# Local attention with resident keys and queries in patch order, and constants of three stages loaded in order of use

**Trace summary.** The page is one execution under the profiler, slowest core; times in us unless marked ns, Lnnn a source line. Parts: engine busy times, 40 slices in busy tenths (PEclk is TensorE's granted clock), DMA queues, the critical chain, the costliest instruction groups (busy, mean ns, idle before and its releaser), DMA issues. The chain is left out here.

```text
span 5054.4 us, 111111 instructions
## 1 busy us (share of the span) xinstructions
PE 4617.2 (91%) x42376; PEld 3103.1 (61%) x42376; DVE 3894.2 (77%) x7484; ACT 3937.8 (78%) x4967; POOL 618.5 (12%) x680
## 2 busy tenths in 40 slices
PE   7777769586999999999999999999999999978996
PEld 4455556352666666666666666666666666655664
DVE  7666745494888888888888888888888888867667
ACT  4355534253999999999999999999999999964452
POOL 3233323251000000000000000000000000001110
PEclk9888889797999999999999999999999999999998
DMA  6666623378999999999999999999999999961112
GB/s 189 195 155 157 160 92 111 106 252 256 341 358 360 352 357 359 339 350 357 352 359 363 351 343 357 353 352 357 364 339 352 361 347 339 340 237 46 41 33 67
DMA packets 530843, 1376.89 MB, mean 272 GB/s; under 512 B 49281, under 2 KB 253953, under 8 KB 525249
## 3 DMA queue, kind: packets, MB, share of 16 engines
q1 hardware_dynamic: 520064, 1357.88, 77.9%
q0 software_dynamic: 8192, 8.40, 0.5%
q10 hardware_dynamic: 2112, 4.19, 0.2%
HBM read 720.11 MB, written 650.18 MB: 271 GB/s over the span
## 5 line engine op out<-in xcount | busy, mean ns | idle before, releaser
L2126 DVE TENSOR_TENSOR f_lo<-f_t_ps,f_hi 128x512 f16<-128x512 f32 x2048 | 1319.7, 686 | 362.3 <-ACT f_hi L2170 308.1
L2176 ACT ACTIVATE f_s<-f_s,f_neg_max 128x1024 f32<-128x1024 f32 x1024 | 1171.7, 1144 | 1.3 <-DVE f_neg_max L2119 1.3
L2068 PE MATMUL f_t_ps<-f_id,f_s 128*128 128x128 f32 x8192 | 1122.8, 280 | 9.4 <-DVE f_lo L2126 9.4
L2164 ACT ACTIVATE f_g<-f_g_ps 128x1024 f32<-128x1024 f32 x1024 | 1050.1, 1025 | 96.8 <-PE f_g_ps L2023 56.4
L2068 PEld LDWEIGHTS f_t_ps<-f_id,f_s 128*128 128x128 f32 x8192 | 874.8, 141 | 377.0 <-issue 299.1
L2170 ACT ACTIVATE f_hi<-f_t_ps 128x1024 f16<-128x1024 f32 x1024 | 1050.1, 1025 | 13.6 <-PE f_t_ps L2068 12.8
L2112 DVE CUSTOM_DVE_ANT_0 f_s<-f_s_ps,f_s,f_run_max 128x1024 f32<-128x1024 f32 x768 | 979.7, 1276 | 25.2 <-PE f_s_ps L2058 12.7
L2016 PE MATMUL f_g_ps<-f_p,f_qv 128*128 128x512 f16 (+1 forms) x2240 | 618.1, 365 | 39.2 <-DMA f_qh<-q_tab 31.7
L2080 PE MATMUL f_o_ps<-f_v,f_hi 128*128 128x129 f16 x8192 | 650.8, 221 | 0.4 <-ACT f_hi L2170 0.4
L2050 PE MATMUL f_s_ps<-f_k,f_qc 128*128 128x512 f16 x2048 | 611.9, 380 | 19.5 <-DVE f_run_max L2112 18.6
L2080 PEld LDWEIGHTS f_o_ps<-f_v,f_hi 128*128 128x128 f16 x8192 | 563.4, 98 | 12.1 <-ACT f_hi L2170 0.5
(11 more groups left out here) (225 smaller groups left out, 5877.1 us busy)
## 6 DMA issues: line engine op xcount, KB each, us to landing
f_s<-g_tab SPq DMA_DIRECT2D x1024, 512.0 KB, 5.9
g_tab<-f_g SPq DMA_DIRECT2D x768, 512.0 KB, 4.8
g_tab<-f_g SPq DMA_DIRECT2D x256, 576.0 KB, 4.5
win_k<-qk_t SPq DMA_DIRECT2D x64, 448.0 KB, 10.1
qk_t<-qkv_qk_o SPq DMA_DIRECT2D x32, 512.0 KB, 4.5
q_tab<-tab_qo SPq DMA_DIRECT2D x16, 1024.0 KB, 4.5
win_v<-v_rows SPq DMA_DIRECT2D x128, 110.0 KB
v_tab<-tab_vo SPq DMA_DIRECT2D x16, 516.0 KB
```

The source lines that it names most:

```text
L2068: tr = nc.tensor.transpose(t_ps[:, k, :], s_sb[:, n % RING, k * P:(k + 1) * P], id_sb[:])
L2126: nc.vector.tensor_tensor(lo_sb[:, n % 2, ks], t_ps[:, ks], hi_sb[:, n % 2, ks], ALU.subtract).then_inc(lo_half, 1)
L2164: nc.scalar.activation(g_sb[:, c * CH:(c + 1) * CH], g_ps[:], ACT.Copy).then_inc(g_copied, 1)
L2176: nc.scalar.activation(s_sb[:, n % RING], s_sb[:, n % RING], ACT.Exp, bias=neg_max[:, t % 2:t % 2 + 1], scale=sc).then_inc(exped, 1)
```

**Old kernel.**

- time, median of 3 runs: 5066.53 us (5065.58 to 5067.83)
- time of the profiled execution: 5056.13 us
- its span: 5054.4 us
- busy over the span: PE 4617.2 (91%), DVE 3894.2 (77%), ACT 3937.8 (78%), POOL 618.5 us (12%)
- transfers: 1376.89 MB, mean 272 GB/s
- local attention, 240 to 640 us: 59 of 64 patch stores issued, DMA engines 68% busy, 157 GB/s
- local attention, first and last use of its probabilities: between 200 and 250 us, between 650 and 700 us
- loads of keys in 240 to 640 us: 60 issues of 448.0 KB, 10.4 us median to landing
- loads of queries in 240 to 640 us: 30 issues of 256.0 KB, 7.1 us
- final stage, PE's first wait for constants: 17.8 us

**Task.**

```python
def _L0(x):
    h = rope2d(rmsnorm(x, norm1_w))
    x = x + neighborhood_attn(h, w_qkv, w_proj, b_proj)      # k = 7, head dim 64
    x = x + geglu(rmsnorm(x, norm2_w), ff1_w, ff1_b, ff2_w, ff2_b)
    return x

def neighborhood_attn(x, w_qkv, w_proj, b_proj):
    qkv = x @ w_qkv
    ...
    logits = jnp.einsum('bxynd,bxynkd->bxynk', qh, kn) * scale
    attn = jax.nn.softmax(logits, axis=-1)
    out = jnp.einsum('bxynk,bxynkd->bxynd', attn, vn).reshape(B, H, W, C)
    return out @ w_proj + b_proj

t = _to_tokens(_L0(x))
t = t + _L1_attn(_ln_t(t), ...)   # q, k, v, relative positions, softmax, Wout
t = t + _L1_ffn(_ln_t(t), ...)    # top half of the tokens by a router, gelu
```

**Modification.** In the QKV stage queries are written to memory in patch order, and the scale of the fp16 halves moves from the two copies out of PSUM into the row norm. In local attention each band's new 8 rows of keys are loaded once, high half in partitions 0 to 63 and low half in 64 to 127, and stay for the whole image; the queries are loaded twice over as high and low tiles, in three buffers and already in patch order, so that GpSimd's copies are gone. SyncE issues the values (8 buffers in place of 4), ScalarE the keys, GpSimd the queries and the stores. VectorE handles a step's low part ahead of the patch's end. Three stages (`layer0_mlp_phase`, `tables_phase`, `ffn_phase`) load their constants in the order of their use, with a semaphore for each group of them. In the tables stage the centring moves from VectorE to ScalarE, and the variance's scale and offset are computed with the offset taken from a tile. The flash stage is as it was.

```diff
--- before.py
+++ after.py
@@ -245,10 +257,12 @@
                 act.wait_ge(qk_made, made(t))
 
                 act.wait_ge(stored[par], 48 * (i + 1))
-                nc.scalar.activation(qk_o[:, par, 0], qk_ps[:], ACT.Copy, scale=Q_SCALE).then_inc(qk_hi, 1)
+                for c in range(2):
+                    nc.scalar.activation(in_patches(qk_o[:, par, 0, c]), by_patch(qk_ps[:, c]), ACT.Copy)
+                nc.scalar.activation(qk_o[:, par, 0, 2:4], qk_ps[:, 2:4], ACT.Copy).then_inc(qk_hi, 1)
                 act.wait_ge(v_made, made(t))
-                nc.scalar.activation(v_o[:, par, :, :, 0], v_ps[:].rearrange("p k (h d) -> p k h d", h=NH), ACT.Copy,
-                                     scale=V_SCALE).then_inc(v_hi, 1)
+                nc.scalar.activation(v_o[:, par, :, :, 0], v_ps[:].rearrange("p k (h d) -> p k h d", h=NH), ACT.Copy
+                                     ).then_inc(v_hi, 1)
 
             norm(0, 0, 0)
...
@@ -263,7 +277,8 @@
 
             def rotate(t, i, par):
                 dve.wait_ge(squared, made(t))
-                nc.vector.tensor_scalar(ms[:, par], ss[:, par], 1.0 / C, 1e-6, ALU.mult, ALU.add).then_inc(meaned, 1)
+                nc.vector.tensor_scalar(ms[:, par], ss[:, par], 1.0 / C / ROW_UP ** 2, 1e-6 / ROW_UP ** 2,
+                                        ALU.mult, ALU.add).then_inc(meaned, 1)
                 dve.wait_ge(rooted, made(t))
                 nc.vector.reciprocal(rs[:, par], sd[:, par]).then_inc(inverted, 1)
...
@@ -295,12 +310,14 @@
                     rotate(t + 2, i + 1, par)
 
                 dve.wait_ge(qk_hi, made(t))
-                nc.vector.scalar_tensor_tensor(out=qk_o[:, par, 1], in0=qk_ps[:], scalar=Q_SCALE, in1=qk_o[:, par, 0],
-                                               op0=ALU.mult, op1=ALU.subtract).then_inc(qk_lo, 1)
+                for c in range(2):
+                    nc.vector.tensor_tensor(in_patches(qk_o[:, par, 1, c]), by_patch(qk_ps[:, c]),
+                                            in_patches(qk_o[:, par, 0, c]), ALU.subtract)
+                nc.vector.tensor_tensor(qk_o[:, par, 1, 2:4], qk_ps[:, 2:4], qk_o[:, par, 0, 2:4], ALU.subtract
+                                        ).then_inc(qk_lo, 1)
...
@@ -379,7 +396,10 @@
     NK = KEY_Y * KEY_X
     CUTS = ((0, 5), (5, 10), (10, 14))
     EXP_SCALE = HD ** -0.5 / SCORE_SCALE
-    VB = 4
+    VB = 8
+    QB = 3
+    GROUP = WIN_Y * cols
+    groups = batches * bands
 
     def place_of(u):
...
@@ -405,9 +425,8 @@
         mask_sb = m.sb("mask", [P, 9, NK], F16)
         ident = m.sb("id", [P, P])
         id_big = m.sb("id_big", [P, P], F16)
-        q_raw = m.sb("q_raw", [P, 2, NH, WIN_Y * cols], F16)
-        q_sb = m.sb("q", [P, 2, NH, across, P], F16)
-        k_sb = m.sb("k", [P, 2, 2, NH, KEY_Y * cols], F16)
+        q_sb = m.sb("q", [P, QB, 2, NH, across, P], F16)
+        k_sb = m.sb("k", [P, batches, NH, rows_ * cols], F16)
         v_sb = m.sb("v", [P, VB, 3, NH * 2 * HD], F16)
         mx = m.sb("mx", [P, 2, 2])
...
@@ -435,25 +454,25 @@
         ctx.callback(m.clear_semaphores)
         block = ctx.enter_context(nc.Block())
 
+        hi, lo = (qk_t[a].rearrange("(a h d) t -> a d h t", a=2, h=NH) for a in range(2))
+
+        def load_queries(eng, g):
+            t0 = g * GROUP
+            if g >= QB:
+                eng.wait_ge(scored, per_band * (g - QB + 1))
+            for part, src in ((0, hi), (1, lo)):
+                for half in range(2):
+                    eng.dma_start(q_sb[half * HD:(half + 1) * HD, g % QB, part].rearrange("p h c t -> p h (c t)"),
+                                  src[0][:, :, t0:t0 + GROUP]).then_inc(q_in[g % QB] if g else q_first, 16)
+
+        def load_keys(eng, g):
+            b, t0 = g // bands, (g % bands) * GROUP
+            for half, src in ((0, hi), (1, lo)):
+                eng.dma_start(k_sb[half * HD:(half + 1) * HD, b, :, t0:t0 + GROUP],
+                              src[1][:, :, g * GROUP:(g + 1) * GROUP]).then_inc(k_in[g], 16)
+
         @block.sync
         def _(sp):
-            def load_band(g):
-                b, y, _ = place_of(g * across)
-                par = g % 2
-                if g >= 2:
-                    sp.wait_ge(scored, per_band * (g - 1))
-                t0 = b * rows_ * cols + y * WIN_Y * cols
-                k0 = b * rows_ * cols + top_of(y) * cols
-                hi, lo = (qk_t[a].rearrange("(a h d) t -> a d h t", a=2, h=NH) for a in range(2))
-                if g >= 2:
-                    sp.wait_ge(q_placed, NH * (g - 1))
-                sp.dma_start(q_raw[0:HD, par], hi[0][:, :, t0:t0 + WIN_Y * cols]).then_inc(q_in[par], 16)
-                sp.dma_start(q_raw[HD:P, par], lo[0][:, :, t0:t0 + WIN_Y * cols]).then_inc(q_in[par], 16)
-                for part, src in ((0, hi), (1, lo)):
-                    for half in range(2):
-                        sp.dma_start(k_sb[half * HD:(half + 1) * HD, par, part], src[1][:, :, k0:k0 + KEY_Y * cols]
-                                     ).then_inc(k_in[par], 16)
-
             def load_values(u):
                 b, y, x = place_of(u)
                 if u >= VB:
@@ -463,27 +482,11 @@
                     sp.dma_start(v_sb[0:(r1 - r0) * KEY_X, u % VB, c], patch(v, row, (r1 - r0, KEY_X))
                                  ).then_inc(v_in[u % VB], 16)
 
-            def store(u):
-                b, y, x = place_of(u)
-                sp.wait_ge(out_made, u + 1)
-                row = b * rows_ * cols + y * WIN_Y * cols + x * WIN_X
-                sp.dma_start(patch(ctx_out, row, (WIN_Y, WIN_X)), o_sb[:, u % 2].rearrange("p h d -> p (h d)")
-                             ).then_inc(stored[u % 2], 16)
-
-            load_band(0)
             sp.dma_start(ident[:], identity).then_inc(const_in, 16)
+            load_queries(sp, 0)
             sp.dma_start(mask_sb[:], masks).then_inc(const_in, 16)
-            for u in range(VB):
+            for u in range(units):
                 load_values(u)
-            load_band(1)
-            for u in range(units):
-                if u % across == 2 and u // across + 2 < units // across:
-                    load_band(u // across + 2)
-                store(u)
-                if u + VB < units:
-                    load_values(u + VB)
-            for p in range(2):
-                sp.wait_ge(stored[p], 16 * (units // 2))
 
         @block.tensor
         def _(pe):
@@ -491,8 +494,14 @@
                 u = n // 2
                 g, (b, y, x) = u // across, place_of(u)
                 if n % per_band == 0:
-                    pe.wait_ge(q_placed, NH * (g + 1))
-                    pe.wait_ge(k_in[g % 2], 64 * (g // 2 + 1))
+                    if g == 0:
+                        pe.wait_ge(q_first, 64)
+                    else:
+                        pe.wait_ge(q_in[g % QB], 64 * (g // QB + (g % QB > 0)))
+                    if y == 0:
+                        pe.wait_ge(k_in[g], 32)
+                    if y + 1 < bands:
+                        pe.wait_ge(k_in[g + 1], 32)
                 if n >= 2:
                     pe.wait_ge(exped, 2 * (n - 2) + 2)
                 kind = 3 * kind_of(y, bands) + kind_of(x, across)
@@ -500,10 +509,11 @@
                     h = 2 * (n % 2) + a
                     to = s_ps[:, n % 2, a, 0:NK]
                     nc.tensor.matmul(to, id_big[:], mask_sb[:, kind], start=True, stop=False)
+                    k = k_sb[:, b, h].rearrange("p (y x) -> p y x", x=cols)[:, top_of(y):top_of(y) + KEY_Y,
+                                                                            left_of(x):left_of(x) + KEY_X]
                     for part in range(2):
-                        k = k_sb[:, g % 2, part, h].rearrange("p (y x) -> p y x", x=cols)[:, :, left_of(x):left_of(x) + KEY_X]
-                        mm = nc.tensor.matmul(to.rearrange("p (y x) -> p y x", x=KEY_X), q_sb[:, g % 2, h, x], k, start=False,
-                                              stop=(part == 1))
+                        mm = nc.tensor.matmul(to.rearrange("p (y x) -> p y x", x=KEY_X), q_sb[:, g % QB, part, h, x], k,
+                                              start=False, stop=(part == 1))
                 mm.then_inc(scored, 1)
 
             def turn(n):
@@ -576,10 +586,10 @@
             for n in range(-2, N + 1):
                 if n + 2 < N:
                     find_max(n + 2)
+                if 0 <= n < N:
+                    low_part(n)
                 if n >= 2 and n % 2 == 0:
                     finish(n // 2 - 1)
-                if 0 <= n < N:
-                    low_part(n)
 
         @block.scalar
...
@@ -603,6 +613,8 @@
                     nc.scalar.activation(pt[0:5 * KEY_X, n % 2, 0, a], t_ps[0:5 * KEY_X, a, 0:3 * P], ACT.Copy
                                          ).then_inc(pt_hi, 1)
 
+            for g in range(3):
+                load_keys(act, g)
             act.wait_ge(const_in, 32)
```

(213 more changed lines are left out.)

28 lines of the change are left out of this document (9 added, 19 removed).

**Outcome.** Faster: a run takes 2.4% less time than it did.

The changed kernel takes 4950.36 us (median of 4 runs, 4944.38 to 4956.73) against 5067.18 us for the kernel before (4 runs): a ratio of 0.9764, 95% interval 0.9751 to 0.9777, or 117 us less. The profiled execution took 4956.73 us and spans 4954.9 us. Before it was 5056.13 and 5054.4 us, 11 us under that kernel's median, so the two traces differ by only 99.5 us.

What follows compares the result with a forecast made beforehand. No engine is full in local attention, where input stalls cost time; DVE, then PE, bounds the tables stage's steady part. 108 + 10 + 20 + 12 + 17 - 3 = 164 us less gives 4902 us, range 4855 to 4955.

Steps and rivals of the forecast that it cites:

- I expect 5.1 us a patch: 64 x 1.7 is about 108 us less: Local attention: fewer key bytes and values on their own queue cut input stalls, from 6.8 to 5.1 us a patch, 108 us.
- PE bounds it then: about 17 us less: Tables stage's steady part: centring and most of the four-element operation's time leave DVE, PE then bounds it, 17 us less.
- The starts: Waits for constants shrink at stage starts: MLP some 10 us less, tables about 20, final about 12.
- The QKV stage: QKV stage: same bytes written, with smaller pieces on ACT and DVE, 3 us more at most.
- The way to the other side: Local attention: GpSimd's issues set the pace at 9 us a patch, losing 140 us: 5147 us; slower by over 0.2%: 0.02.

**Why the prediction was right in its direction and too large in its size.**

Measured were 4950.36 us against a forecast of 4902 (range 4855 to 4955). The direction was right, and the time lies 4.6 us inside the range's upper end: the range held by its width, as the largest term was too large and one term had the wrong sign. By stages of the traces, with flash attention left out, the gain was 108.6 us of the 164 forecast.

**The main cause of the measured outcome.** Local attention's steady part (what follows its first scores) went from 428.3 to 345.9 us, and most of that is the key bytes. With the keys kept for an image, and nothing else of the change, the kernel took 5004.06 us beside 5071.57 for the kernel before, and that part took 366.7 us: 61.6 of the 82.4 us. The rest came with the divided issuing: the changed kernel with all transfers on one queue needs 370.6 us there, 24.7 more. The same division without fewer key bytes brought 29.5 us there and cost 7.5 at the start (5057.15 us in all, beside 5070.63); in that run ScalarE stood still 52.3 us while it issued large loads. So, whichever comes first, the key bytes with what else changed account for 53 to 62 us and the division for 21 to 30. Eight value buffers alone took nothing off that part (434.7 us; the kernel 5081.5).

**The step that failed most: "I expect 5.1 us a patch: 64 x 1.7 is about 108 us less".** The mechanism, stalls at the patches' inputs and not a full engine, was right. The size was not: the steady part takes 345.9 / 64 = 5.4 us a patch, and started from 428.3 / 64 = 6.7, so 82 us came. PE is busy 5.0 us a patch by the forecast's own figure, so 5.1 leaves 0.1 us a patch for stalls, and for that it gave no reason. The steady part lies 19.5 us over 64 x 5.1, and PE still waits 24.2 us for values, in 8 waits, 0.4 us a patch. Here is one, in the timeline of PE in the changed kernel:

```profile
366.67 0.69 PE L541 MATMUL win_o_ps<-win_v,win_pt 110*128 110x128 f16 x12
...
376.55 1.14 PE L541 MATMUL win_o_ps<-win_v,win_pt 110*128 110x128 f16 x12 [5.16 <-DMA win_v<-v_rows]
```

SyncE's issue of a value load hung for 9.24 us from 362.5 us on, when GpSimd and ScalarE had just issued a band's queries and the next keys. In 2 us windows (clock, DMA share, GB/s at the end of a line) the DMA engines are full in that time, and the clock falls in the stall:

```profile
362.00:364.00 2.00, 1.00 1.10 232
...
368.00:370.00 2.00, 1.00 0.95 201
...
372.00:374.00 2.00, 1.00 0.30 85
...
376.00:378.00 2.00, 0.50 0.37 111
```

A stall is paid twice: after 5.16 us of waiting, 12 such matmuls take 1.14 us in place of 0.69, since the granted clock is 0.50 (1.2 GHz) where it was 1.00 (2.4 GHz) before the stall. The forecast put the stalls down to values that stand behind large key loads and store waits on one queue; the runs show the size of the key loads as the larger part of that. With the query loads spread over a band's patches the waits for values were 34.7 us, not fewer, so the burst of queries is not the reason for what is left. With one queue no issue of a value load took over 2.4 us, once the key bytes were fewer, though the DMA share reached 1.10 there too. The long ones come with several issuing engines, and why is open. The Trainium skill ("DMA: Bandwidth & Descriptors", section "Issuing engines are not separate DMA queues") says that transfers run on the same 16 engines whoever issues them and that more issuers save only issuing time. The runs agree in part. In windows of 2 us the DMA share reaches 1.10 with one queue as with three, and the issuing alone divided took only 13.5 us off the kernel; but in the steady part the division brought 29.5 us, and 24.7 with fewer key bytes, where on the one queue GpSimd waited 192.5 us for its stores, against 33.5 with the stores on a queue of their own. The same page, section "Why a DMA increments its semaphore by 16 and not by 1", has the number of DMA engines of one transfer divide the sizes of its slowest dimensions, which by an estimate from that rule would be 5 and 4 engines for a value load of 5 or 4 rows of 22; no run here shows how many worked.

**A term that was left out: the stage's start.** It grew from 16.0 to 25.8 us. Three engines now put queries for three bands, keys for three and values for eight patches in flight together with the mask, which takes 22.1 us to land, and PE's first scores wait for it (34.7 us at the stage's edge). With one queue in order of use the mask landed in 8.8 us and the start took 15.1 us.

**The tables stage's steady part: "PE bounds it then: about 17 us less".** It took 6.0 us more (204.4 against 198.4). Both halves of the step failed. The four-element operation of the variance cost 1344 ns as before (1323), though its form changed. And centring, 1.38 us a step on VectorE before, became 2.07 us on ScalarE, inside a loop of works that wait for one another on both engines and that, by the timeline, sets a step; no run took it out of the loop. With the centring put after the keys' copies, DVE's wait only moved to the next copy (17.7 us), and the part took 200.4 us. VectorE's share fell from 95% to 85%, the step was not shortened.

**The starts.** The tables stage's start gave 28.4 us for 20 forecast, the MLP stage 12.8 for 10, nearly all ahead of its first wide matmul, the final stage 4.6 for 12. In the last, the wait of 17.8 us for constants gave way to waits for the first rows, so its first wide projection came only 7.8 us earlier in the stage (37.6 us after its first load in place of 45.4), and what follows took 3.2 us longer, for which no run shows a cause. The QKV stage took 3.8 us more, for 3 at most in the forecast.

**The way to the other side.** The forecast's case for a slower kernel, GpSimd's issues as the pace at 9 us a patch, did not come: its issues took 0.65 us each, it was busy 168.37 of 320 us, and a patch took 5.4 us.

**What to carry to other kernels.**

Where several kinds of transfers stall one stage, take out repeated bytes first: here that gave 61.6 us of the stage's steady part by itself, dividing the issuing 29.5, and more buffers on the one queue nothing. An engine that computes should issue few and small loads. Order of use matters at a stage's start even more when three engines issue, since each sends its lookahead at once. Work taken off a full engine shortens a step only if it also leaves the loop of dependencies; add that loop up through all engines before the gain is booked.

**What the runs showed of the hardware.**

An issue of a transfer is time of the issuing engine: 0.64 us for the median key load on ScalarE, up to 9.24 us for a value load on SyncE when the DMA share was about 1.0 and three engines issued, and 4 us for six loads on ScalarE, which computed nothing meanwhile. With one queue and the same bytes the longest issue of a value load took 2.3 us.

VectorE's operation on four elements takes 1.3 to 1.5 us in nearly every step of the tables stage, where it ends together with an operation of GpSimd, and 0.16 us in the first step, where GpSimd is idle. In the timeline of the changed kernel:

```profile
871.75 0.16 DVE L1245 SCALAR_TENSOR_TENSOR tab_ve<-tab_mv,tab_eps_sb 128x4 f32<-128x4 f32 x1
...
971.59 2.07 POOL L1340 TENSOR_TENSOR tab_vo<-tab_vs,tab_vo 128x1024 f16<-128x1024 f32 x1 [1.36 <-ACT tab_vo L1228]
...
972.23 1.44 DVE L1245 SCALAR_TENSOR_TENSOR tab_ve<-tab_mv,tab_eps_sb 128x4 f32<-128x4 f32 x1
...
975.12 0.16 DVE L1254 SCALAR_TENSOR_TENSOR tab_nm<-tab_mv,tab_rs 128x4 f32<-128x4 f32 x1
```

GpSimd's subtraction ends at 973.66 us and VectorE's operation at 973.67; the same kind of operation at 975.12, with GpSimd idle, takes 0.16 us. In the kernel before the other form (one input and two constants) took 1.46 us beside the same GpSimd operation. The Trainium skill ("SBUF — State Buffer", section "SBUF: two separate sides") says that an operation of VectorE in a mode of two ports, or with two inputs from SBUF when GpSimd's operation reads SBUF, and one of GpSimd exclude each other on a shared pair of ports for a whole instruction. By that rule the new form falls under it by its two inputs, and the old one if it ran in a mode of two ports, which no run here shows; the trace agrees with it for both, 1323 and 1344 ns.
